# Projections, row norms and modulation chunks split into two token halves around the first attention half

## What was changed

Queries and keys 0 to 1023 are half 0, the others half 1; `qc` counts blocks of 512 tokens. The q and k/v projections become functions of `qc`, the norm rows functions of the half, with squares in `k2b` and `q2b` of 1024 columns that lie where other tiles are no longer (or not yet) used. The order becomes: q, k, v of `qc` 0 and 1; norm rows of half 0; modulation chunks 6 and 7; q of `qc` 2 and 3; first attention half, with k, v of `qc` 2 and 3 emitted inside it after steps 1 and 5; its output projection; norm rows of half 1; modulation chunks 8 and 9. The two rows of -1 in `k_aug` and the ones in `va` are set per `qc`.

```diff
-        for p in range(4):
-            for qc in range(4):
+        def emit_qproj(qc, alias_rd=()):
+            for p in range(4):
...
-        for qc in range(4):
+        def emit_kv(qc):
...
+            P.op("v", lambda e, qc=qc: e.memset(
+                k_aug[32:33, 512 * qc:512 * (qc + 1)], -1.0), wr=[b_kaug])
+            P.op("v", lambda e, qc=qc: e.memset(
+                k_aug[96:97, 512 * qc:512 * (qc + 1)], -1.0), wr=[b_kaug])
...
+        def emit_knorm(half, alias_rd):
+            P.op("v", lambda e, half=half: e.tensor_tensor(
+                k2b[:, :], k_aug[:, 1024 * half:1024 * half + 1024],
+                k_aug[:, 1024 * half:1024 * half + 1024], ALU.mult),
+                rd=[b_kaug] + alias_rd, wr=[b_k2b, b_rd])
+            for g in range(2):
+                for cc in range(2):
+                    qc = 2 * half + cc
...
+                hi = 2 * half + 2
+                P.op("v", lambda e, hi=hi: e.reduce_max(
+                    knm1[0:1, 0:1], knm_p[0:1, 0:hi], axis=AX),
+                    rd=[b_knmp], wr=[b_knm1])
+                P.dma("s", lambda e, g=g, half=half: e.dma_start(
+                    out=knm_gg[g:g + 1, half:half + 1], in_=knm1[0:1, 0:1]),
+                    rd=[b_knm1], wr=[b_knmgg])
+
+        def emit_qnorm(p, half, alias_rd, zreg):
+            P.op("v", lambda e, p=p, half=half: e.tensor_tensor(
+                q2b[:, :], q_aug[:, p, 1024 * half:1024 * half + 1024],
+                q_aug[:, p, 1024 * half:1024 * half + 1024], ALU.mult),
+                rd=[b_qaug[p]] + alias_rd, wr=[b_q2b, b_wkus])
+            for cc in range(2):
+                qc = 2 * half + cc
                 ps, b_p = next_ps()
...
+                P.op("v", lambda e, half=half, ps=ps: e.tensor_scalar_mul(
+                    nrm2[0:2, :], ps[0:2, :], knm_gg[0:2, half:half + 1]),
+                    rd=[b_p, b_knmgg], wr=[b_nrm2] + zreg,
                     extra=([b_zdump.w] if b_zdump.w else []))
                 P.op("s", lambda e, qc=qc: e.activation(
                     bbf[0:2, 512 * qc:512 * (qc + 1)], nrm2[0:2, :], ACT.Sqrt),
-                    rd=[b_nrm2], wr=[b_bbf])
-            P.dma("s", lambda e, p=p: e.dma_start(
-                out=q_aug[32:33, p, :], in_=bbf[0:1, :]),
+                    rd=[b_nrm2], wr=[b_bbf] + zreg)
+            P.dma("s", lambda e, p=p, half=half: e.dma_start(
+                out=q_aug[32:33, p, 1024 * half:1024 * half + 1024],
+                in_=bbf[0:1, 1024 * half:1024 * half + 1024]),
                 rd=[b_bbf], wr=[b_qaug[p]])
...
+        for qc in (0, 1):
+            emit_qproj(qc)
+            emit_kv(qc)
+        emit_knorm(0, [])
+        for p in range(4):
+            emit_qnorm(p, 0, [], [])
         mod_chunk(6)
         pull_pc(3)
         mod_chunk(7)
         pull_pc(3)
-        mod_chunk(8)
-        pull_pc(3)
-        mod_chunk(9)
-        pull_pc(3)
...
         _psb[0] = (2, 3)
+        emit_qproj(2, [b_pT[0], b_pT[1]])
+        emit_qproj(3, [b_pT[0], b_pT[1]])
+        b1 = []
+        for _qc in (2, 3):
+            b1.append(lambda qc=_qc: emit_kv(qc))
+        _stp = [0]
         for _ in attn_steps(0):
+            if _stp[0] % 4 == 1 and b1:
+                b1.pop(0)()
             pull_pc(2)
+            _stp[0] += 1
         pull_pc(len(pc_units))
         attn_out_half(0)
+
+        emit_knorm(1, [])
+        for p in range(4):
+            emit_qnorm(p, 1, [], [b_z[1]])
+        mod_chunk(8)
+        mod_chunk(9)
+        pull_pc(6)
```

More of the change, by code:

```diff
@@ L276, in build_program @@
         silu_s = at("silu_s", [128, 2, 512], BF16, 47232)
+        q2b = at("q2b", [128, 1024], BF16, 51456)
+        k2b = at("k2b", [128, 1024], BF16, 53504)
         pc_in = at("pc_in", [128, 3, 1024], F32, 73984)
@@ L331, in build_program @@
         b_zdump = NB()
+        b_q2b = NB()
+        b_k2b = NB()
         b_pcout = [NB(), NB()]
@@ L700, in build_program @@
         pull_wp(len(wp_units))
-        for p in range(4):
-            for qc in range(4):
+        def emit_qproj(qc, alias_rd=()):
+            for p in range(4):
                 ps, b_p = next_ps()
-                rdl = [b_wqaug] + [b_hT[4 * qc + u] for u in range(4)]
+                rdl = [b_wqaug] + [b_hT[4 * qc + u] for u in range(4)] + list(alias_rd)
                 tok = None
@@ L748, in build_program @@
                     va[:, i, 33:65], ps2[:, 32:64]), rd=[b_p2], wr=[b_va])
[L749 to L758, removed]
+            P.op("v", lambda e, qc=qc: e.memset(
+                va[:, 4 * qc:4 * qc + 4, 32:33], 1.0), wr=[b_va])
@@ new lines, in emit_kv @@
+            P.op("v", lambda e, qc=qc: e.memset(
+                va[:, 4 * qc:4 * qc + 4, 65:66], 1.0), wr=[b_va])
+        def emit_knorm(half, alias_rd):
[6 more added lines that the diff above has]
+                    qc = 2 * half + cc
+                    ps, b_p = next_ps()
+                    P.op("t", lambda e, g=g, cc=cc, ps=ps: e.matmul(
+                        ps[0:1, :], ob2[:, g:g + 1], k2b[:, 512 * cc:512 * (cc + 1)],
+                        start=True, stop=True),
+                        rd=[b_k2b, b_ob2c, b_rd] + alias_rd, wr=[b_p])
+                    P.op("v", lambda e, qc=qc, ps=ps: e.reduce_max(
+                        knm_p[0:1, qc:qc + 1], ps[0:1, :], axis=AX),
+                        rd=[b_p], wr=[b_knmp])
+                hi = 2 * half + 2
[5 more added lines that the diff above has]
+                    rd=[b_knm1], wr=[b_knmgg])
@@ L759, in build_program @@
+        def emit_qnorm(p, half, alias_rd, zreg):
[5 more added lines that the diff above has]
+                qc = 2 * half + cc
                 ps, b_p = next_ps()
-                P.op("t", lambda e, g=g, qc=qc, ps=ps: e.matmul(
-                    ps[0:1, :], ob2[:, g:g + 1], k2[:, 512 * qc:512 * (qc + 1)],
+                P.op("t", lambda e, cc=cc, ps=ps: e.matmul(
+                    ps[0:2, :], ob2[:, :], q2b[:, 512 * cc:512 * (cc + 1)],
@@ L762, in build_program @@
                     start=True, stop=True),
[L763 to L785, removed]
+                    rd=[b_q2b, b_ob2c] + alias_rd, wr=[b_p])
@@ L788, in build_program @@
                     bbf[0:2, 512 * qc:512 * (qc + 1)], nrm2[0:2, :], ACT.Sqrt),
-                    rd=[b_nrm2], wr=[b_bbf])
-            P.dma("s", lambda e, p=p: e.dma_start(
-                out=q_aug[32:33, p, :], in_=bbf[0:1, :]),
+                    rd=[b_nrm2], wr=[b_bbf] + zreg)
+            P.dma("s", lambda e, p=p, half=half: e.dma_start(
+                out=q_aug[32:33, p, 1024 * half:1024 * half + 1024],
+                in_=bbf[0:1, 1024 * half:1024 * half + 1024]),
                 rd=[b_bbf], wr=[b_qaug[p]])
-            P.dma("s", lambda e, p=p: e.dma_start(
-                out=q_aug[96:97, p, :], in_=bbf[1:2, :]),
+            P.dma("s", lambda e, p=p, half=half: e.dma_start(
+                out=q_aug[96:97, p, 1024 * half:1024 * half + 1024],
+                in_=bbf[1:2, 1024 * half:1024 * half + 1024]),
                 rd=[b_bbf], wr=[b_qaug[p]])
[L797 to L803, removed]
+        for qc in (0, 1):
[4 more added lines that the diff above has]
+            emit_qnorm(p, 0, [], [])
         mod_chunk(6)
@@ L809, in build_program, with z_guard_now @@
         pull_pc(3)
-        mod_chunk(8)
-        pull_pc(3)
-        mod_chunk(9)
-        pull_pc(3)
+        def z_guard_now():
+            out = list(b_bbf.r) + list(b_nrm2.r)
+            for bb in (b_bbf, b_nrm2, b_zdump):
+                if bb.w:
+                    out.append(bb.w)
+            return out
         def gate_dma(e_, buf):
@@ L1029, in emit_z @@
                             psf[zb][64 * hh:64 * hh + 32, :]),
-                            rd=[b_ps[zb]], wr=[b_z[pk]], extra=z_guard)
+                            rd=[b_ps[zb]], wr=[b_z[pk]], extra=z_guard_now())
                         P.op("s", lambda e, rrow=rrow, zb=zb: e.activation(
```

## The program it belongs to

```python
mod = (silu(c) @ wmod).reshape(8, 6, 1, -1)           # wmod 1024 x 6144
sa, ca, ga, sb, cb, gb = mod[:, 0], ..., mod[:, 5]    # ga, gb kept away from zero
h = layernorm(x) * (1 + ca) + sa
# attention: 8 heads of 128, 2 KV heads with a latent of 32, causal, T = 2048
q = h @ wq
k = (h @ wk_down) @ wk_up                              # per KV head
v = (h @ wv_down) @ wv_up
x = x + ga * (softmax(causal(q k^T * scale)) v) @ wo
h = layernorm(x) * (1 + cb) + sb
# feed-forward: a shared expert and the top 2 of 8 experts (1024 -> 512 -> 1024)
shared = silu(h @ W_shared_gate) * (h @ W_shared_up) @ W_shared_down
y = (silu(h @ W_gate[e]) * (h @ W_up[e])) @ W_down[e]
x = x + gb * (shared + sum over e of combine[:, e] * y[e])
```

## The kernel as it stood

| | before |
|---|---|
| time, median of 2 runs | 2006.0 us (1981.23 to 2030.76) |
| the profiled execution, own time | 1960.82 us |
| its span | 1959.3 us (cores 1934.9 to 1959.3) |
| PE busy | 1300.9 us (66%) |
| DVE busy | 696.3 us (36%) |
| ACT busy | 492.0 us (25%) |
| POOL busy | 218.0 us (11%) |
| granted TensorE clock, mean of the core | 0.777 |

### One profiled run, no edit

One profiled execution on the slowest core, in us unless ns is written; L12 is line 12 of the kernel. 1 busy time (PEld: TensorE's weight loads), 2 busy tenths in 40 slices (PEclk: granted clock), 3 DMA queues, 4 the chain that ended last, 5 costly groups with the idle time before them and its releaser, 6 DMA issues.

```text
span 1959.3 us, 20592 instructions; the slowest of 8 cores (1934.9 to 1959.3 us)
## 1 busy us (share of the span) xinstructions
PE 1300.9 (66%) x5238; PEld 485.5 (25%) x5238; DVE 696.3 (36%) x1250; ACT 492.0 (25%) x912; POOL 218.0 (11%) x226
## 2 busy tenths in 40 slices
PE   4614232374176652659988988999514699999998
PEld 0102111122011111222333333333112233333333
DVE  0342334433215543233332333323633433333333
ACT  0031222112106642434423332332232100000110
POOL 0010011435447710000000000000000000000000
PEclk8855555597585565667999999999856799999999
DMA  8921033877897720001111221121100011112224
GB/s 271 245 88 36 8 107 108 270 246 247 251 301 216 216 90 0 1 23 43 38 49 46 63 65 35 52 65 64 44 1 1 22 65 65 65 65 65 67 80 177
DMA packets 90178, 194.01 MB, mean 99 GB/s; under 512 B 13924, under 2 KB 13988, under 8 KB 90068
## 3 DMA queue, kind: packets, MB, share of 16 engines
q1 hardware_dynamic: 64848, 130.64, 22.1%
q10 hardware_dynamic: 16388, 33.59, 5.8%
q0 software_dynamic: 8832, 28.45, 3.7%
HBM read 155.92 MB, written 36.70 MB: 98 GB/s over the span
## 4 chain that ended last, share of the span: by engine, by line
PE 60%; DVE 13%; issue 10%; ACT 9%; DMA 6%; ACTq 1%; DVEq 1%; POOL 0%; POOLq 0%
PE ps L925 14%; PE ps L892 13%; PE ps L907 13%; DMA stage<-wmod 4%; PE ps L1063 4%; PE ps L545 4%; PE ps L446 3%; PE ps L1006 3%; ACT h1b L531 2%; DVE h1b L538 2%; DVE h1b L535 2%; DVE st_sm L498 2%; PE ps L708 1%; PE ps L599 1%; DMA q_aug<-bbf 1%
## 5 line engine op out<-in xcount | busy, mean ns | idle before, releaser
L925 PE MATMUL ps<-down_bf,act_e 128*128 128x512 bf16 x1152 | 289.0, 384 | 33.6 <-PE ps L925 13.5
L892 PE MATMUL ps<-hT,gate_bf 128*128 128x512 bf16 x1152 | 290.9, 398 | 20.0 <-ACT r_t L861 14.1
L907 PE MATMUL ps<-hT,up_bf 128*128 128x512 bf16 x1152 | 283.2, 390 | 1.3 <-PE ps L892 0.7
L545 PE MATMUL ps<-ident,h1b 128*128 128x128 f32 x256 | 69.1, 424 | 314.9 <-DVE h1b L538 311.5
L915 DVE TENSOR_TENSOR act_e<-ps,silu_s 128x512 bf16<-128x512 f32 x144 | 99.6, 692 | 431.0 <-PE ps L907 386.5
L934 DVE SCALAR_TENSOR_TENSOR x_res<-ps,comb,x_res 128x512 f32<-128x512 f32 x256 | 192.1, 751 | 147.4 <-PE ps L925 144.3
L901 ACT ACTIVATE silu_s<-ps 128x512 bf16<-128x512 f32 x144 | 86.0, 597 | 530.1 <-PE ps L892 530.0
L1068 ACT ACTIVATE pT<-ps 128x512 bf16<-128x512 f32 (+3 forms) x320 | 158.9, 531 | 172.5 <-PE ps L1063 160.1
L892 PEld LDWEIGHTS ps<-hT,gate_bf 128*128 128x128 bf16 x1152 | 114.2, 101 | 171.6 <-issue 63.7
L446 PE MATMUL ps<-stage,c_si 128*1 128x512 f32 x192 | 108.9, 709 | 66.4 <-DMA stage<-wmod 66.3
L907 PEld LDWEIGHTS ps<-hT,up_bf 128*128 128x128 bf16 x1152 | 115.0, 100 | 149.7 <-issue 38.2
(11 more groups left out here) (116 smaller groups left out, 819.0 us busy)
## 6 DMA issues: line engine op xcount, KB each, us to landing
stage<-wmod ACTq DMA_DIRECT2D x96, 256.0 KB, 8.1
gate_bf<-wc_g SPq DMA_DIRECT2D x72, 256.0 KB, 4.9
up_bf<-wc_u SPq DMA_DIRECT2D x72, 256.0 KB, 3.3
down_bf<-wc_d SPq DMA_DIRECT2D x72, 256.0 KB, 3.9
pc_in<-w_gate SPq DMA_DIRECT2D x64, 256.0 KB, 4.9
pc_in<-w_up SPq DMA_DIRECT2D x64, 256.0 KB, 4.0
pc_in<-w_down SPq DMA_DIRECT2D x32, 512.0 KB, 4.3
wc_g<-pc_o POOLq DMA_DIRECT2D x36, 256.0 KB, 4.8
```

What stands on the lines that cost most here:

```text
L545: tok = P.op("t", lambda e, dc=dc, u=u, pt=pt: e.transpose(pt[:, 128 * u:128 * (u + 1)], h1b[:, 128 * dc:128 * (dc + 1)], ident32[:]), rd= ...
L892: tok = P.op("t", lambda e, buf=buf, hc=hc, qc=qc, dc=dc, psg=psg: e.matmul(psg[:, :], gate_bf[:, buf, dc, 128 * hc:128 * (hc + 1)], hT[:, ...
L907: tok = P.op("t", lambda e, hc=hc, qc=qc, dc=dc, psu=psu: e.matmul(psu[:, :], up_bf[:, dc, 128 * hc:128 * (hc + 1)], hT[:, dc, 512 * qc:51 ...
L925: tok = P.op("t", lambda e, i=i, dch=dch, hc=hc, psd=psd: e.matmul(psd[:, :], act_e[:, hc, 128 * i:128 * (i + 1)], down_bf[:, hc, 512 * dc ...
```

## Measured

The kernel now needs 1.8% more time.

The changed kernel takes 1990.85 us (median of 11 runs, 1986.9 to 2067.01) where the kernel before takes 1958.26 us (median of 10 runs on the same chip, 1951.94 to 2035.43). The ratio, with disturbed runs of both left out, is 1.0179, 95% interval 1.0154 to 1.0203: slower by 1.8%, or about 35 us. That the kernel became slower is clear of the noise; whether by more than 2% is not decided.

What follows compares the result with a forecast made beforehand. The prediction saw a serial string no engine fills before the first attention half. Norm rows +23, chunks +7, q projection +6, k/v +4 summed to about +40 us on 1960 to 1980: 2006 us, range 1972 to 2042.

Steps and rivals of the forecast that it cites:

- the main mechanism: Between first layer norm and first attention half: splitting pays the fixed part of the small-eviction and transfer chain twice, +23 us.
- the base: Whole kernel before the change: taken as 1960 to 1980 us, to which about +40 us was added.
- the price of a second start-up for the modulation chunks: Modulation chunks run as two pairs, each with its own start-up: about 38 and 28 us against 59, so +7 us.
- the price of a lower clock for the q projection: Second half of the q projection, behind the chunks, runs at a clock between its two levels: +6 us.
- Norm rows: Before and after first attention half: 37 us q and 10 k, then 28 and 9; 84 against 61, +23 us.
- k/v of half 1 inside the attention: In the first attention half: scores wait about 7 us a block; 6 us and some 4 of memsets saved before; +4.
- The other side: First attention half: TensorE stays at upper level, each round loses some 8 us; about 1950 us; faster by over 2%: 0.06.

## Looking back

### Why the prediction was right or wrong

The forecast was slower by about 40 us, on a base given as 1960 to 1980 us. Measured were about 35 us, on 1958 us. The direction and the main mechanism hold. Four steps failed: the base; the price of a second start-up for the modulation chunks (+7 us, measured none); the price of a lower clock for the q projection (+6 us, measured none); and a new wait for the k/v weights, about 10 us, that the sum put at nothing. That the sum came out near is in part luck, as shown below.

**The main cause is the second round of norm rows (the rows of `q_aug` that carry the bound on the score), in series behind the first attention half.** Leaving out that round alone took the kernel from a ratio of 1.0179 to 0.9951, 44 us; 33 of them are the round itself, 7 the head start that it denies to the modulation chunks behind it, 1.3 a ScalarE table load, and the last 3 are within the noise. What the split returned in the first round, with the q rows at 38 us instead of 50, does not pay for that. With both rounds and everything else back in front of the attention, the kernel was still 21 us slower than before (ratio 1.0109).

**Base: failed.** The absolute figure, 2006 us, was 15 us above the 1990.85 measured, some 8 of them in the base (2006 less 40 is 1966, measured 1958.26). It also happened to equal the 2006.0 us given as the time before, a median of two runs of which one was 2030.76; read against that figure it says no change, where the text says 40 us more and the runs showed 35. The base should have been one stated number, the profiled execution's 1960.8 us.

**Norm rows, forecast 84 us against 61: the mechanism right, 3 us too high.** Measured were 81: 10 for k and 38 for q in the first round (47 forecast together), 33 in the second (37 forecast). A q tile is two evictions of 0.75 us on VectorE, two square roots of 0.64 us on ScalarE and two transfers, the second of which starts when the first has landed. Halving the tokens halves the evictions and square roots and leaves the transfers: 1.6 us each with DMA quiet, 2 to 4.8 us under the weight conversion.

**Chunks, forecast +7 us for two start-ups: failed.** In the changed kernel the pairs take 34.5 and 24 us, 58.5 together, where the four took 59: no cost. Moved alone, with no norm rows at their side, they made the kernel 8 us faster (ratio 0.9959): the front lost 25.1 us and the stretch behind the attention grew by 17.0. The forecast took 38 us for the first pair and 28 for the second, as if each had to begin with an uncovered wait for its data. Behind the attention ScalarE has nothing left to do, so it issues the transfers under the output projection, and the first chunk follows that without a wait. The changed kernel puts the norm rows into just that gap.

**q projection, forecast +6 us for a lower clock: failed.** The granted clock was 1.00, the upper of its two levels, in its second half; that half took 14.5 us, and the matmuls took 379 ns before and after. The 0.78 of the chunks in front is a mean over both levels: 0.55 in their first 13 us, 1.00 in their last 6.5, so the q projection began with the clock already up.

**k/v of half 1 inside the attention, forecast +4 us net at 7 us a block: the mechanism right.** The attention grew by 13.1 us and some 7 were saved in front, +6 net. With the two blocks put ahead of it the kernel was 6 us faster (ratio 1.0148): the engines take their instructions in order, so a block in the middle costs what a block in front costs, only at the lower clock (8 of its matmuls in 3.59 us instead of 1.89) and with the scores waiting.

**The wait for the k/v weights, not in the forecast at all: about 10 us.** The k/v projection of the first 512 tokens now comes after 32 q matmuls instead of 128, some 20 us earlier, and the weights are not there: TensorE stood 9.5 to 14.6 us on the eight cores. With both q projections in front of it the kernel was 9 us faster (ratio 1.0131). The wait was hidden before, so no idle time in the old profile showed it; the time of the last weight cast in that profile, 432.6 us, beside that of the first q matmul, 417.9, did: 32 q matmuls take 7 us.

So the total came out close because some 16 us charged too much (chunks 7.5, clock 5.5, norm rows 3) stood against 13 charged too little (the weights' wait 10.6, the k/v blocks 2).

**The other side, forecast as 1950 us if the added matmuls kept TensorE at its upper level through the attention: did not come.** The granted clock was 0.63 in the first round of the attention, with the blocks in it, and 0.50, the lower level, in the three others; before, it was 0.56 in the first round and 0.50 in the next two.

What stays open: whether the norm rows of half 1 could be hidden inside the attention's rounds, and how much of the 44 us is lost when they are; and whether the two transfers of a q tile, which go to different rows, could be in flight together. Neither was tried.

### What to carry to other kernels

- A serial ring whose time is fixed steps (small evictions, tiny transfers that wait for each other) does not halve with its data. Split it only if the second part lands where another engine's work hides it; "behind the attention" is not hidden when everything after it waits in program order.
- Before moving work earlier, look up when each of its inputs is ready, not whether it waited before: an early consumer lays bare loads that a longer neighbour had covered. And interleaving a block into a stream that is bound by its order hides nothing: here it cost as much as in front, and the lower clock on top.
- Try the parts of a reordering one at a time: here one of them, the two late chunks, was a gain of 8 us when made alone, inside a change that lost 35.

### What the runs showed of the hardware that was not expected

- The same 2 KB transfer within the core's memory took 1.6 us in the quiet stretch and 2 to 4.8 us with the DMA engines 0.8 to 0.9 busy; a 4-byte one 1.6 us and up to 6.2. In these chains of tiny transfers the neighbour's traffic mattered more than their size.
- The granted clock reached its upper level (1.00) in the last 6.5 us of the chunks' stretch, with TensorE busy 3.9 of them, and held it through the 14.5 us of the q projection, but stayed at the lower level (0.50) in three rounds of the attention in which TensorE was busy 17 of 26 us.
